# The cosine stage's context normalised and turned among the first mixture's blocks, and the stage begun with keys and values

## The edit

A new class in the first mixture loads the context into z (free there once the rows are stored) at the fifth weight load, takes its moments at blocks 5 to 8, scales it at blocks 12 to 15, turns it into zT at blocks 18 to 21, one group of four tiles per block, and stores the turned context to device memory ahead of the 29th weight load. The cosine stage loads this stored context in place of the raw one and no longer takes its moments, scales or turns it. Its TensorE order at the start becomes: keys 0, values 0, turn of z group 2, keys 1, turn of z group 3, both units of queries, values 1. VectorE's sums of the next unit are placed ahead of the scaling of the unit before.

```diff
--- before.py
+++ after.py
@@ -192,6 +192,7 @@
         self.z_rows = nc.dram_tensor("z_rows", (TILES * P, D), F32).ap()
         self.l0_out = nc.dram_tensor("l0_out", (2 * TILES * P, D), F32).ap()
         self.l2_out = nc.dram_tensor("l2_out", (2 * TILES * P, D), F32).ap()
+        self.ctx_normed = nc.dram_tensor("ctx_normed", (P, DC * TILES * P), F32).ap()
         self.positions = [[[nc.dram_tensor(f"positions{b}_{a}_{c}", (P, H // DC * (T - P * a)), F32).ap() for c in range(DC)]
                            for a in range(2)] for b in range(B)]
 
@@ -1279,6 +1280,70 @@
                 self.next.norm.pool_final(g)
 
 
+class CosineContext:
+
+    STATS_AT, ROOTS_AT, SCALED_AT, TURNED_AT, STORED_AT = 5, 7, 12, 18, 28
+
+    def __init__(self, k):
+        self.k = k
+        cols = k.small[:, 1136:1152]
+        self.load = k.loads("cosine_context_loaded", 2)
+        self.stored = k.loads("cosine_context_stored", 1)
+        self.cols = cols
+        self.moments = Moments(k, "own", k.z, k.own_moments)
+        self.normed = k.counter("ctx_normed", "dve").reserve(GROUPS)
+
+    def reserve(self, uses):
+        self.turn = Turn(self.k, uses, self.k.z, self.k.zT, 0, scale=self.cols[:, 0:2], bias=self.cols[:, 2:4])
+
+    def add(self, j):
+        if 0 <= j - self.TURNED_AT < GROUPS:
+            self.turn.add()
+
+    def sp_load(self):
+        k = self.k
+        k.nc.sync.dma_start(self.cols, k.d["L2_xattn_cols"]).then_inc(self.load.up(), 16)
+        k.nc.sync.dma_start(k.z[:, :, :], by_tile(k.d["ctx"])).then_inc(self.load.up(), 16)
+
+    def sp_store(self):
+        k = self.k
+        for mark in self.turn.done(GROUPS - 1):
+            k.sp.wait_ge(*mark)
+        k.nc.sync.dma_start(k.ctx_normed, k.zT[:, :, :].rearrange("p c t -> p (c t)")).then_inc(self.stored.up(), 16)
+
+    def dve(self, j):
+        k = self.k
+        g = j - self.STATS_AT
+        if 0 <= g < GROUPS:
+            k.dve.wait_ge(self.load)
+            self.moments.dve(g)
+        g = j - self.SCALED_AT
+        if 0 <= g < GROUPS:
+            k.dve.wait_ge(self.moments.rooted, g + 1)
+            for i in range(4 * g, 4 * g + 4):
+                last = self.moments.scaled(k.z, i)
+            last.then_inc(self.normed.up(), 1)
+        if 0 <= j - self.TURNED_AT < GROUPS:
+            self.turn.dve(j - self.TURNED_AT)
+
+    def act(self, j):
+        if 0 <= j - self.TURNED_AT < GROUPS:
+            self.k.act.wait_ge(self.load)
+            self.turn.act(j - self.TURNED_AT)
+
+    def pe(self, j):
+        g = j - self.TURNED_AT
+        if 0 <= g < GROUPS:
+            self.turn.pe(g, (self.normed, g + 1))
+
+    def pool(self, j):
+        if 0 <= j - self.ROOTS_AT < GROUPS:
+            self.moments.pool(j - self.ROOTS_AT)
+
 class L0Mixture(Mixture):
 
 
@@ -1313,6 +1378,8 @@
         u = self.uses = Uses(k)
         self.router = Router(k, u, self.norm, self.fetch.loaded, BLOCKS, None, True)
         self.turn, self.gu, self.hid_use, self.y_use = [u.add("dve")], [], [], []
+        self.cosine = CosineContext(k)
+        self.cosine.reserve(u)
         for j in range(BLOCKS + 1):
             if j < BLOCKS:
                 self.gu.append([u.add("dve", 2)])
@@ -1324,6 +1391,7 @@
                     self.turn.append(u.add("dve"))
             if j:
                 self.y_use.append(u.add("act"))
+            self.cosine.add(j)
         self.context = k.context = L1Context(k, u)
         u.close()
         self.silu_in = k.counter("silu_written", "act").reserve(BLOCKS * self.HALVES)
@@ -1384,6 +1452,7 @@
                 self.pe_turn(j + 1)
             if j:
                 self.pe_out(j - 1)
+            self.cosine.pe(j)
         for g in range(GROUPS):
             self.context.keys.pe(g, [(self.context.fetch.loaded,)])
         for g in range(GROUPS):
@@ -1420,6 +1489,8 @@
                 if j >= 3:
                     act.wait_ge(*self.y_out(j - 3))
                 nc.scalar.copy(self.y[(j - 1) % 2], use.bank(u)[:, 0:D]).then_inc(use.empties(u), 1)
+            self.cosine.act(j)
+        act.wait_ge(self.cosine.stored)
         self.next.act_decay()
         for stored in self.y_stored:
             act.wait_ge(stored)
@@ -1467,6 +1538,8 @@
             if j < BLOCKS:
                 self.dve_half(j, 1)
                 self.dve_turn(j + 1)
+            self.cosine.dve(j)
+        dve.wait_ge(self.cosine.stored)
         self.next.dve_decay()
         self.dve_combine()
 
@@ -1488,6 +1561,7 @@
             pool.wait_ge(*self.uses.emptied(self.y_use[j]))
             pool.wait_ge(*self.router.choices_in())
             self.scatter(j, self.k.l0_out, self.y[j % 2], j)
+            self.cosine.pool(j)
             if j == BLOCKS - 3:
                 self.next.pool_diagonals()
         self.context.pool()
@@ -1500,6 +1574,11 @@
         for j in range(BLOCKS):
             if j >= self.RING:
                 sp.wait_ge(*self.uses.filled(self.y_use[j - self.RING]))
+            if j == self.RING:
+                sp.wait_ge(self.z_stored)
+                self.cosine.sp_load()
+            if j == self.cosine.STORED_AT:
+                self.cosine.sp_store()
             e = nc.sync.value_load(k.block_expert[0:1, j:j + 1], min_val=0, max_val=E - 1)
             nc.sync.dma_start(self.wbuf[j % self.RING], k.d["L0_ffn_w"][bass.ds(e, 1), :, :].rearrange(
                 "e p n -> p (e n)")).then_inc(self.ring[j % self.RING].up(), 16)
@@ -1507,6 +1586,7 @@
         self.next.fetch.sp()
         sp.wait_ge(*self.uses.filled(self.y_use[BLOCKS - self.RING + 1]))
         self.context.fetch.sp()
+        sp.wait_ge(self.cosine.stored)
         self.sp_combine(k.l0_out)
 
 
@@ -2598,38 +2678,35 @@
         self.k, s, d = k, k.slab, k.d
         INNER = self.inner = d["L2_xattn_wq"].shape[1]
         MT = self.MT = INNER // P
-        self.cT = s[2].rearrange("p (c t) -> p c t", c=DC)
+        self.cT = s[1].rearrange("p (c t) -> p c t", c=DC)
         self.wq, self.wk = weight(s[0], 0, DC, INNER), weight(s[0], 2048, DC, INNER)
         self.wv, self.wo = weight(s[6], 0, DC, INNER), weight(s[6], 2048, MT, D)
         self.w1, self.w2 = weight(s[4], 0, DC, INNER), weight(s[4], 2048, MT, D)
         cols = s[8][:, 0:16]
         self.bo, self.b2 = s[8][:, 16:272], s[8][:, 272:528]
-        self.ctx = s[1].rearrange("p (i c) -> p i c", i=TILES)
         g1, b1n, g2, b2n = (cols[:, 2 * n:2 * n + 2] for n in range(4))
         self.b1 = cols[:, 8:16]
         self.gain_in = k.loads("gain_loaded", 1)
-        self.fetch = Fetch(k, (self.ctx, by_tile(d["ctx"])),
+        self.fetch = Fetch(k, (s[1], k.ctx_normed),
                            *[(w, by_chunk(d["L2_xattn_" + n])) for w, n in
                              ((self.wk, "wk"), (self.wv, "wv"), (self.wq, "wq"), (self.wo, "wo"))],
                            *[(w, d["L2_xattn_" + n].to_broadcast([P, D])) for w, n in ((self.bo, "bo"), (self.b2, "b2"))],
                            gain=(self.gain_in, cols, d["L2_xattn_cols"]))
         self.norm = Norm(k, (g1, b1n, self.gain_in))
-        self.normed = s[3].rearrange("p (i c) -> p i c", i=TILES)
 
         def halves(slab, n):
             return slab[:, n:n + 2048].rearrange("p (a n) -> p a n", a=2)
 
         self.kn, self.vv = [halves(s[3], 0), halves(s[5], 0)], [halves(s[3], 2048), halves(s[5], 2048)]
-        self.qn = [halves(s[1], 0), halves(s[8], 656)]
-        self.qT = s[1][:, 2048:4096].rearrange("p (m t) -> p m t", m=MT)
+        self.qn = [halves(s[2], 0), halves(s[8], 656)]
+        self.qT = s[2][:, 2048:4096].rearrange("p (m t) -> p m t", m=MT)
         self.kv = s[7][:, 0:1024].rearrange("p (m e) -> p m e", m=MT)
         self.oT = s[7][:, 1024:3072].rearrange("p (m t) -> p m t", m=MT)
         self.squares = s[7][:, 3072:4096].rearrange("p (h e) -> p h e", h=H)
         self.hid = [s[n].rearrange("p (m t) -> p m t", m=MT) for n in (3, 1)]
-        self.ctx_moments, self.own = Moments(k, "own", self.ctx, k.own_moments), Moments(k, "own", k.z, k.own_moments)
+        self.own = Moments(k, "own", k.z, k.own_moments)
 
         u = self.uses = Uses(k)
-        self.ctx_turn = Turn(k, u, self.normed, self.cT, 0, scale=g1, bias=b1n)
         self.k_use, self.v_use, self.q_use, self.kv_use, self.qT_use, self.oT_use = [], [], [], [], [], []
         self.wo_use, self.turn_use, self.h_use, self.out_use = [], [], [], []
 
@@ -2641,10 +2718,10 @@
         def queries():
             self.q_use.extend(u.add("dve", 2) for _ in range(2))
 
-        self.q_use.extend(u.add("sums", 2) for _ in range(2))
-        for g in range(GROUPS):
-            self.ctx_turn.use.append([u.add(engine, 1, 4 + 2 * (g % 2) + c) for c, engine in enumerate(("dve", "act"))])
-        context()
+        for uses, engine, at in ((self.k_use, "dve", 0), (self.v_use, "act", 2), (self.k_use, "dve", 4),
+                                 (self.q_use, "dve", 0), (self.q_use, "dve", 6), (self.v_use, "act", 2)):
+            uses.append(u.add(engine, 2, at))
```

(86 more changed lines are left out.)

## The computation

```python
# layer 0, mixture: every token goes to its 2 best of 8 experts
x = x + _L0_ffn_ref(_layernorm(x), w_router, w_gate, w_up, w_down)
...
def _L2_xattn_ref(Q, K, V, wq, wk, wv, wo, bo, w1, b1, w2, b2, ln1_g, ln1_b, ln2_g, ln2_b):
    Qn = _layernorm(Q, ln1_g, ln1_b)
    Kn = _layernorm(K, ln1_g, ln1_b)
    Vn = _layernorm(V, ln1_g, ln1_b)
    q = _split_heads(Qn @ wq, B, Nq)          # 16 heads of 64
    k = _split_heads(Kn @ wk, B, Nk)
    v = _split_heads(Vn @ wv, B, Nk)
    qn = _l2norm(q)                           # every head's row divided by its length
    kn = _l2norm(k)
    attn = jnp.einsum('bhqd,bhkd->bhqk', qn, kn)
    out = jnp.einsum('bhqk,bhkd->bhqd', attn, v)
    x = Q + out.transpose(0, 2, 1, 3).reshape(B, Nq, INNER) @ wo + bo
    xn = _layernorm(x, ln2_g, ln2_b)
    h = jax.nn.gelu(xn @ w1 + b1, approximate=False)
    return x + h @ w2 + b2
...
x = x + _L2_xattn_ref(_layernorm(x), ctx_1024, ctx_1024, ...)   # K and V are both the context
```

## Baseline

| what | before |
|---|---|
| time, median of 3 (lowest to highest) | 2588.45 us (2584.2 to 2589.84) |
| the profiled execution's own time | 2592.72 us |
| its span | 2591.3 us |
| TensorE busy | 2342.1 us (90%) |
| VectorE busy | 1214.3 us (47%) |
| ScalarE busy | 926.0 us (36%) |
| GpSimd busy | 571.9 us (22%) |
| mean granted clock of TensorE | 0.951 |

### Its profile

How to read it: one execution, slowest core, us unless ns; L and a number is a source line. 1 busy time by engine, 2 the same in 40 slices (tenths; PEclk the granted TensorE clock), 3 DMA queues, 4 the chain that set the end, 5 groups by cost and what they waited for, 6 DMA issues and landing times. The chain is left out here.

```text
span 2591.3 us, 34524 instructions
## 1 busy us (share of the span) xinstructions
PE 2342.1 (90%) x13630; PEld 1591.8 (61%) x13630; DVE 1214.3 (47%) x2321; ACT 926.0 (36%) x2502; POOL 571.9 (22%) x587
## 2 busy tenths in 40 slices
PE   6885999998898899897899999699986899989999
PEld 5774777767676565333566566588873488744555
DVE  5763222256687472676333421400007466767442
ACT  2211222233674371664222332122223455525331
POOL 1541222231101010212344310233212100043210
PEclk9987999999999899898999999699998999989999
DMA  5015878840001000301000000323316833110000
GB/s 170 1 33 223 302 302 301 302 171 11 1 2 54 1 2 7 128 1 33 1 1 1 1 1 1 129 68 104 108 35 246 322 147 122 68 29 1 9 9 17
DMA packets 75383, 224.29 MB, mean 87 GB/s; under 512 B 9359, under 2 KB 52757, under 8 KB 65238
## 3 DMA queue, kind: packets, MB, share of 16 engines
q1 hardware_dynamic: 67894, 204.82, 21.7%
q0 software_dynamic: 7328, 17.26, 2.0%
HBM read 178.68 MB, written 45.17 MB: 86 GB/s over the span
## 5 line engine op out<-in xcount | busy, mean ns | idle before, releaser
L221 PE MATMUL psum<-arena 128*128 128x256 f32 (+4 forms) x3716 | 985.0, 422 | 15.9 <-ACT arena L231 3.9
L221 PEld LDWEIGHTS psum<-arena 128*128 128x128 f32 (+1 forms) x3716 | 680.0, 186 | 278.2 <-issue 128.5
L263 POOL TENSOR_SCALAR x_moments<-x_moments 128x4 f32<-128x4 f32 x48 | 12.8, 266 | 842.7 <-DVE x_moments L256 842.3
L1974 DVE TENSOR_REDUCE small<-psum 128x4 f32<-128x1024 f32 (+1 forms) x112 | 137.1, 1224 | 113.5 <-PE psum L1885 65.7
L1244 POOL DMA_INDIRECT l_out<-arena,slot_tables x79 | 78.8, 998 | 407.2 <-ACT arena L1422 233.5
L3632 PE MATMUL psum<-arena 128*128 128x512 bf16 x768 | 166.2, 379 | 0.0
L1947 ACT ACTIVATE arena<-psum,small 128x128 f32<-128x128 f32 (+1 forms) x384 | 149.1, 414 | 47.8 <-DVE small L1974 47.7
L1449 DVE TENSOR_TENSOR arena<-arena,psum 128x352 f32<-128x352 f32 x78 | 40.7, 522 | 253.4 <-ACT arena L1400 253.4
L1985 DVE COPY arena<-psum 128x512 f32<-128x512 f32 x224 | 143.5, 681 | 1.6 <-PE psum L1896 1.4
L1880 PE MATMUL psum<-arena 32*128 32x128 f32 (+1 forms) x1280 | 131.8, 336 | 0.0
L1947 ACT ACTIVATE z<-psum,small 128x128 f32<-128x128 f32 (+1 forms) x256 | 104.0, 426 | 74.9 <-DVE small L1974 74.9
(11 more groups left out here) (361 smaller groups left out, 3483.0 us busy)
## 6 DMA issues: line engine op xcount, KB each, us to landing
arena<-L_ffn_w_in SPq DMA_DIRECT2D x39, 2176.0 KB, 8.6
arena<-L_ffn_W_in SPq DMA_DIRECT2D x16, 1024.0 KB, 7.8
positions<-arena SPq DMA_DIRECT2D x16, 1024.0 KB, 5.2
arena<-positions SPq DMA_DIRECT2D x16, 1024.0 KB, 7.9
arena<-l_out SPq DMA_DIRECT2D x16, 512.0 KB, 7.4
positions<-arena SPq DMA_DIRECT2D x16, 512.0 KB, 5.2
arena<-positions SPq DMA_DIRECT2D x16, 512.0 KB, 8.7
arena<-ctx_in SPq DMA_DIRECT2D x2, 2048.0 KB, 10.1
```

Source lines behind the costliest of these rows:

```text
L221: last = nc.tensor.matmul(out, lhsT, rhs, start=(n == 0), stop=(n == len(pairs) - 1))
L1974: nc.vector.reduce_max(self.minus_top(h), use.bank(u).rearrange("p (h l) -> p h l", l=L), AX_X, negate=True).then_inc(self.topped.up(), 1)
```

## On the chip

The edit saved 0.98% of the run time.

| what | before | after |
|---|---|---|
| time, median (lowest to highest) | 2588.89 us (2584.2 to 2589.84) | 2568.28 us (2562.44 to 2568.83) |
| ratio, 95% interval | | 0.9902 (0.9887 to 0.9917) |
| profiled execution's own time / span | 2592.72 / 2591.3 us | 2568.09 / 2566.6 us |
| TensorE busy, mean granted clock | 2342.1 us, 0.951 | 2334.7 us, 0.953 |

The kernel became faster: the medians differ by 20.6 us (0.8%); the ratio says 1.0% or 25 us, its interval 21 to 29 us.

The account below looks back on a forecast made before the run. The prediction took TensorE to wait for VectorE's context preparation at the cosine stage's head and to set the pace in the first mixture. Its terms, -28 + 6 = -22 us, gave 2566.5 us, range 2558 to 2576.

Parts of the forecast that it names:

- TensorE waits at the head for the preparation: Head of the cosine stage: TensorE waits while VectorE prepares the context, 1.97 us of work in 5 us at clock 0.50.
- the foreseen one of 6.5 us: Head, kernel before: keys and values end at 1239.18 us, TensorE awaits the last lengths, key-value product starts near 1245.7 us.
- The key-value product comes 27 us earlier: Head of the cosine stage: the key-value product was estimated at 1217 to 1219 us, 27 us earlier.
- the clock gives 1 us more: Head of the cosine stage: a clock that no longer falls may add 1 us to the gain.
- the units' chains: Head: squares, sums, 2.90 us of GpSimd and 1.23 us of scaling run beside TensorE, costing perhaps 1 to 3 us.
- 4.4 us of turns: First mixture: 32 more turns on TensorE, at 0.136 us each, cost 4.4 us.
- 1.5 us of bank and order waits: First mixture: 1.5 us allowed for waits for banks and order, besides the turns.
- The ring of four weight buffers: First mixture: the ring should take up the context's load and store; no separate cost given.
- VectorE has room in the mixture: First mixture: VectorE has 253.4 us of idle time, so moments, scaling and copies should fit.
- The sum of -22 us: Whole kernel: -28 us at the head plus 6 us in the mixture, giving 2566.5 us; chance of faster 0.93.
- The strongest way to be slower: First mixture: context load, store and new work hold up TensorE about 35 us, some 2600 us; chance of slower 0.03.

## Looking back

### Why the prediction was right, and where its terms were off

The main cause of the gain is the head of the cosine stage: from its first product to the products of batch 1 the kernel before took 58.3 to 59.8 us in three traces, the changed kernel 28.2 in two. With only the preparation of the context moved out of the stage it took 42.9 us, with the new order of TensorE's work added 33.3, and with the next unit's sums ahead of the scalings as well 28.2: of 31.6 us, 16.9 are the moved preparation (15.4 of 30.1 by the shorter traces), 9.6 the order and 5.2 the overlap. Against that stand some 4 us of work in the first mixture.

- *TensorE waits at the head for the preparation.* Right. In the kernel before it was busy for 1.97 of 5 us there at a clock of 0.50, in the changed one for 5.00 of 5 at 1.00. Not all of the waiting was for the preparation: a wait of 3.64 us for ScalarE's part of the last z group, and the foreseen one of 6.5 us for VectorE's last scaling, stayed when the preparation alone was moved, and went with the new order and the overlap.
- *The key-value product comes 27 us earlier, and the clock gives 1 us more.* Right in kind, too small. It comes 53.5 - 24.2 = 29.3 us earlier, since the units' chains, for which 1 to 3 us were allowed, hide beside TensorE's work; its one longer wait is 1.19 us for ScalarE's copy of the last values. From there to the products of batch 1 it took 6.3 us at a granted clock of 0.57 and takes 4.0 at 1.00: the clock gave 2.3 us there and not 1. Together 31.6 and not 28; against the two further traces of the kernel before, 28.8 and 1.4, together 30.1. The Trainium skill, "TensorE: Matmul & The Clock Gate", section "What's actually happening", says that the lower level is the default and that activity releases the higher one; the trace agrees, with 0.50 granted where TensorE mostly waited and 1.00 where it worked through.
- *The mixture costs 4.4 us of turns and 1.5 us of bank and order waits.* The turns cost 4 x 0.88 = 3.5 us: eight of them are busy for 1.04 us, but the next products start 0.87 us after them. No wait for banks or order arose: every other block kept its 8.20 us, but for one.
- *The ring of four weight buffers takes up the load and the store of the context.* Wrong for the load in the trace of the first result: the step to the sixth block took 9.17 us instead of 8.20, and TensorE waited 0.70 us for expert weights, whose load SyncE had issued behind that of the context on the same queue. In the five traces of kernels with this load the step cost 0, 0.06, 0.45, 0.97 and 1.07 us. The Trainium skill, "DMA: Bandwidth & Descriptors", section "Two DMAs through the same engine are not ordered", says that within one queue of one DMA engine descriptors start in order; the wait agrees with that. The store cost nothing that a block shows. With the work in the mixture done and not used, the kernel took 3.9 us more than the kernel before (1.0 to 6.7), where 6 were predicted.
- *VectorE has room in the mixture.* Right: moments at blocks 5 to 8 and scaling at blocks 12 to 15 lengthened none of them; the one step of 9.17 us ends at 263.31 us, ahead of the first moments at 271.84.
- *The sum of -22 us, 2566.5 us.* The measured 2568.28 us lies close to it, 20.6 us below the median of the kernel before, but that closeness is in part luck. The terms themselves come to -31.6 + 4 = -27.6 us (-26 by the shorter traces), so -22 was too small by 4 to 6. Timed once more beside each other the two kernels took 2598.28 and 2568.52 us, a difference of 29.8 us, ratio 0.9881 (0.9865 to 0.9898). That the first two medians lie only 20.6 us apart comes with the kernel before, whose median was 2588.9, 2593.8 and 2598.3 us in three timings, while the changed kernel's was 2568.3 and 2568.5.
- *The strongest way to be slower, 35 us of stalls in the mixture,* did not come about: the mixture took 327 us before and 331 to 332 after.

What stays open: between the mixture's end and the cosine stage the three traces of the kernel before took 640.1 to 645.3 us and the five of kernels with the work in the mixture 645.0 to 646.3. This goes with the time for which TensorE was granted the lower level, 1.2 GHz, between 560 and 1190 us: the kernel before took 640.1 us with about 55 us of it, and with 65 us either kernel took 645. Whether the change makes the longer time at the lower level more frequent, which would be worth some 3 us on average, was not settled.

### What to carry to other kernels

Work that depends on no earlier result can be moved to a stage where the engines that do most of it idle, here VectorE, ScalarE and GpSimd. What it takes of the engine that sets the pace there, here TensorE, is its price and can be read from that stage's blocks: 8 turns added 0.88 us to a block of 8.20. At the head of the cosine stage, moving the preparation was only about half of the gain; the rest came from giving TensorE the products first whose operands are ready, and from putting the next unit's sum ahead of the wait for GpSimd's 2.90 us. A load put into a queue ahead of a prefetch can make the engine wait once even where the ring has four buffers, while the store, 24 blocks later, lengthened no block.

### What was not expected of the hardware

The same kernel, unchanged, was granted a clock of 0.92, 0.81 and 0.89 in three runs over the same 45 us, 655 to 700 us, in each of which TensorE was busy for 39.45 us, and the stretch from the mixture to the cosine stage took 640.1, 645.3 and 642.6 us. Differences of single stretches below some 5 us therefore need more than one trace of each kernel.
